# Making the softmax row maxima of an eight-head attention half a phase ahead, in query halves

## The edit

The maxima of a group are made by query halves. Each half has 32 matmuls ("m" for the first half, "a" for the second), its own transpose ("T", "t"), its own row transfer of 16x128 values, and its own part of Q. One of them is made per step: in each phase first the last 22 of the present group's second half, then the next group's first half, then 10 of the next group's second half. The other side units, the weighing of V, the statistics and the factors of the group norm get new steps; the factors' matmuls go into the bank of "t", and the statistics are made one piece at a time. The stacks are sent one phase earlier in program order. The number of maxima, scores and other matmuls stays the same.

```diff
-        M_AT = (6, 58)
-        HOLES = [(35, 38)]
-        XN_AT = 12
-
-        HALVES_AT = {"v": (0, 1), "w": (3.5, 5), "K": (28, 29.3), "Q": (30.6, 31.9), "p": (14.5, 17.5, 20.5, 23.5),
-                     "z": (34.9, 2.9)}
+        EARLY = 10
+        LAG = 3
+        ROWS = QUADH * NT // 2
+
+        XN_AT = (32, 34, 36, 36)
+        BN_AT = (8.5, 10.5, 12.5, 14.5)
+
+        SIDE_AT = [{"v": (9, 13), "w": (21.5, 26), "K": (15.5, 31), "Q": (39.5, 41)},
+                   {"v": (8.5, 15), "w": (20, 27), "K": (41, 44), "Q": (46, 53), "p": (12.5, 28.5, 36, 56)}]
+        Z_AT = (39, 8)
+        FIRST_AT = {"k": (0.1, 0.2), "q": (0.3, 0.4), "v": (1, 1.1), "w": (2, 2.1), "K": (8, 10), "Q": (12, 14)}
+        W3_AT = 28
...
-        def side_units(g, first):
-            halves = dict(HALVES_AT)
-            if g == 0 and first:
-                halves |= {"k": (0.5, 0.5), "q": (0.6, 0.6), "v": (1, 1), "w": (2, 2)}
-            if g == 1:
-                halves["s"] = (2.4, 2.4)
-            if g == 0 or first:
-                del halves["p"]
-            units = [(u, at, i) for u, ats in halves.items() for i, at in enumerate(ats)]
-            if first:
-                units = [x for x in units if x[0] != "z" or g == 1 and x[2] == 0]
-            n = QUADH * NT * 2
-            spacing = (M_AT[1] - M_AT[0] - sum(b - a for a, b in HOLES)) / n
-            for i in range(n):
-                at = M_AT[0] + i * spacing
-                for a, b in HOLES:
-                    at += (b - a) * (at > a)
-                units.append(("m", at, i))
-            units.append(("T", M_AT[1] + 1.5, 0))
+        def side_units(g, first=False, last=False):
+            early, late = (0 if last else EARLY), (0 if first and g == 0 else 2 * ROWS - EARLY)
+            tiles = ([("late", a) for a in range(2 * ROWS - late, 2 * ROWS)]
+                     + [("first", a) for a in range(0 if last else 2 * ROWS)] + [("late", a) for a in range(early)])
+            if first and g == 0:
+                halves, step = FIRST_AT, 1
+                ats = [6 + i for i in range(len(tiles))]
+            else:
+                halves, step = dict({} if last else SIDE_AT[g]), STEPS / (4 * ROWS)
+                halves["z"] = Z_AT
+                if first:
+                    del halves["p"]
+                ats = [(i + 0.5) * step - 1 for i in range(len(tiles))]
+            units = [(u, at, i) for u, at_halves in halves.items() for i, at in enumerate(at_halves)]
+            if first and g:
+                units = [x for x in units if x[0] != "z" or x[2] == 0]
+            for (kind, a), at in zip(tiles, ats):
+                units.append(("a" if kind == "late" else "m", at, a))
+                if a == 2 * ROWS - 1:
+                    units.append(("t" if kind == "late" else "T", at + (LAG + 0.01) * step, 0))
             return sorted(units, key=lambda x: x[1])
...
-        WEIGH = [(0, 13), (1, 13), (2, 18), (3, 18), (4, 26), (5, 26), (6, 33), (7, 33)]
+        WEIGH = [(0, 11), (1, 11), (2, 17), (3, 17), (4, 23), (5, 28), (6, 34), (7, 34)]
...
-            QS = sb("QS", [PART, 2, QUADH, N], F32R, stage)
+            QS = sb("QS", [PART, 2, 2, QUADH, HALF], F32R, stage)
...
-                        elif u == "m":
-                            q, tile, h = i // (2 * NT), i // 2 % NT, i % 2
-                            if i % (2 * NT) == 0:
+                        elif u in "am":
+                            q, tile, h = i // NT, i // 2 % (NT // 2), i % 2
+                            group = p if u == "a" and place and i >= EARLY else g
+                            if u == "m" and i % NT == 0:
                                 stacks_filled(e, G, [q])
-                            mm = e.matmul(full, QS[0:STACK, g, q, tile * PART:(tile + 1) * PART],
-                                          KS[0:STACK, g, q, h * HALF:(h + 1) * HALF], start=True, stop=True)
-                        elif u == "T":
-                            all_taken(place, r, k)
-                            mm = e.transpose(full[0:QUADH * NT, 0:PART], MX[:, :], ident[:, :])
+                            mm = e.matmul(full, QS[0:STACK, group, int(u == "a"), q, tile * PART:(tile + 1) * PART],
+                                          KS[0:STACK, group, q, h * HALF:(h + 1) * HALF], start=True, stop=True)
+                        elif u in "tT":
+                            maxima = [j for j, (name, _, a) in enumerate(UNITS[place]) if (name, a) == ("a" if u == "t" else "m", 2 * ROWS - 1)]
+                            all_taken(place, r, maxima[0] + 1)
+                            mm = e.transpose(full[0:ROWS, 0:PART], MX[:, ROWS * (u == "t"):ROWS * (u == "t") + ROWS], ident[:, :])
+                            if u == "t" and norm is not None:
+                                e.wait_ge(stat_done, norm + 1)
+                                for c in range(CT):
+                                    mm = e.matmul(full[:, PART + 2 * c:PART + 2 * c + 2], gmat[:, :], GST[:, c, :], start=True, stop=True)
...
-                        wait(e, row_dma, (P + 1) * 16)
                         for s in range(STEPS):
                             h, j, q = s // (NT * QUADH), s // QUADH % NT, s % QUADH
+                            if s % HALF_STEPS == 0:
+                                wait(e, row_dma, (2 * P + h + 1) * 16)
                             wait(e, exp_done, STEPS * P + s - (1 if p == 0 and s < 2 else SCORE_BANKS - 1))
                             e.matmul(score_bank(s, p), KS[0:STACK + 1, p, q, j * PART:(j + 1) * PART],
-                                     QS[0:STACK + 1, p, q, h * HALF:(h + 1) * HALF],
+                                     QS[0:STACK + 1, p, h, q, :],
...
-                        elif u == "T":
-                            wait(e, row_dma, G * 16)
-                            e.tensor_scalar(MROW[:, :], full[0:QUADH * NT, 0:PART], -1.0, None,
+                        elif u in "tT":
+                            if u == "t" and norm is not None:
+                                e.tensor_copy(MV[:, :, :].rearrange("p t k -> p (t k)"), full[:, PART:PART + 2 * CT])
+                            wait(e, row_dma, (2 * G if u == "T" else 2 * P + 1) * 16)
+                            e.tensor_scalar(MROW[:, :], full[0:ROWS, 0:PART], -1.0, None,
                                             ALU.mult).then_inc(vec_free, 1)
...
-                            events.append((-1, 0, 0, "stats"))
+                            events += [(at, 0, k, "stats") for k, at in enumerate(BN_AT)]
                         for _, _, k, what in sorted(events):
                             if what == "stats":
-                                wait(e, xn_done, CT * norm)
-                                norm_statistics(e, batch(norm_b)).then_inc(mean_done, 1)
+                                if k == 0:
+                                    wait(e, xn_done, CT * norm)
+                                e.bn_stats(BST[:, k // 2, k % 2, :], batch(norm_b)[:, k // 2, k % 2 * HALF:(k % 2 + 1) * HALF])
+                                if k == 2 * CT - 1:
+                                    e.drain()
+                                    for t in range(CT):
+                                        last = e.bn_aggr(MV[:, t, :], BST[:, t, :, :].rearrange("p a b -> p (a b)"))
+                                    last.then_inc(mean_done, 1)
...
-                            events += [(XN_AT + 3 + 2 * c, 0, "x", c) for c in range(CT)]
+                            events += [(at, 0, "x", i) for i, at in enumerate(XN_AT)]
                         if layers[0] != layers[1]:
-                            events.append((XN_AT, 0, "weights", 0))
+                            events.append((W3_AT, 0, "weights", 0))
...
-                        if norm is not None and P is not None:
-                            squares(e, norm)
-                            factors(norm, place, r, layers[2])
...
                                 if norm is not None and h == 0 and j == 3:
-                                    input_low(norm, norm_b, layers[2])
-                                if layers[0] != layers[1] and h == 0 and j == 3:
+                                    squares(e, norm)
+                            if norm is not None and h == 0:
+                                factors(norm, place, r, layers[2])
+                                input_low(norm, norm_b, layers[2])
+                                if layers[0] != layers[1]:
                                     e.wait_ge(w3_high, 1)
                                     e.tensor_tensor(WL[:, :, :], w3_staged, WH[:, :, :].bitcast(F32),
                                                     ALU.subtract).then_inc(w3_split, 1)
-                            if G is not None and h == 0:
+                            if G is not None and h == 1:
...
+                    def maxima(G, h):
+                        e.wait_ge(vec_free, units_taken(G + h, "Tt"[h]))
```

(103 more changed lines are left out.)

25 lines of the change are left out of this document (11 added, 14 removed).

## The program it belongs to

```python
def layer(x, gn_w, gn_b, qkv_w, qkv_b, proj_w, proj_b, residual):   # L2: residual = xn, L3: residual = x
    xn = group_norm(x, 32, eps=1e-5) * gn_w + gn_b                  # (4, 256, 1024)
    qkv = einsum('oc,bct->bot', qkv_w, xn) + qkv_b
    q, k, v = split(qkv.reshape(4 * 8, 96, 1024), 3, axis=1)
    weight = softmax(einsum('bct,bcs->bts', q * s, k * s), axis=-1) # s = 32 ** -0.25
    a = einsum('bts,bcs->bct', weight, v).reshape(4, 256, 1024)
    return residual + einsum('oc,bct->bot', proj_w, a) + proj_b
```

## The kernel as it stood

| what | value |
|---|---|
| median time of three runs | 1786.18 us |
| time of the profiled execution | 1780.42 us, its span 1778.6 us |
| TensorE busy over the span | 1635.6 us (92%) |
| VectorE busy | 1042.0 us (59%) |
| ScalarE busy | 903.9 us (51%) |
| GpSimd busy | 990.9 us (56%) |
| one reduction of a maxima block, VectorE (L1102) | 681 ns, x1024 |
| one exponential, ScalarE (L1212) | 607 ns, x1024 |
| one add of PR into PA, GpSimd (L1259) | 4576 ns, x160 |

### One profiled run, no edit

One profiled execution on the slowest core, in us unless ns is written; L12 is line 12 of the kernel. 1 busy time (PEld: TensorE's weight loads), 2 busy tenths in 40 slices (PEclk: granted clock), 3 DMA queues, 4 the chain that ended last, 5 costly groups with the idle time before them and its releaser, 6 DMA issues.

```text
span 1778.6 us, 25007 instructions
## 1 busy us (share of the span) xinstructions
PE 1635.6 (92%) x8222; PEld 1004.7 (56%) x8222; DVE 1042.0 (59%) x1640; ACT 903.9 (51%) x1488; POOL 990.9 (56%) x394
## 2 busy tenths in 40 slices
PE   4888969999996899999999999999999999999987
PEld 2767758888884554554544545545455454454532
DVE  3665646455443776666765767567666576656621
ACT  3444415344341265565655666556556555555653
POOL 1222303122131187776886778678777687757785
PEclk7999989999997699999999999999999999999999
DMA  4000000000003113113031130330312303033000
GB/s 146 19 18 18 1 1 1 1 1 1 18 1 78 36 37 72 31 43 74 1 72 39 35 90 0 72 72 7 72 25 49 79 20 72 13 85 73 1 25 24
DMA packets 25085, 67.60 MB, mean 38 GB/s; under 512 B 7216, under 2 KB 9072, under 8 KB 24944
## 3 DMA queue, kind: packets, MB, share of 16 engines
q1 hardware_dynamic: 24944, 65.82, 15.1%
HBM read 7.82 MB, written 4.19 MB: 7 GB/s over the span
## 4 chain that ended last, share of the span: by engine, by line
PE 48%; DVE 8%; issue 4%; POOL 3%; DMA 2%; ACT 1%; SPq 1%; DVEq 0%; POOLq 0%; ACTq 0%
PE psO L954 12%; PE psD L89 11%; PE psD L1022 10%; PE psA L1049 7%; DVE BNS L1102 6%; PE psD L966 5%; POOL PA L1259 3%; PE psO L1049 3%; DMA QS<-MROW 2%; ACT PR L1212 1%; DVE sums_turned L1079 1%; DVE A L1083 1%; SPq L1286 1%; SPq L1288 0%; DVE A L1085 0%
## 5 line engine op out<-in xcount | busy, mean ns | idle before, releaser
L1102 DVE TENSOR_REDUCE BNS<-psD 128x1 f32<-128x512 f32 x1024 | 631.1, 681 | 180.7 <-PE psD L1022 180.6
L1259 POOL TENSOR_TENSOR PA<-PA,PR 128x2048 f32<-128x2048 f32 x128 | 585.7, 4576 | 14.2 <-ACT PR L1212 2.0
L1212 ACT ACTIVATE PR<-psA 128x512 f32<-128x512 f32 x688 | 396.3, 607 | 324.7 <-PE psA L1049 281.6
L1022 PE MATMUL psD<-KS,QS 96*128 96x512 f32 x1024 | 420.6, 445 | 17.3 <-DMA QS<-SL 10.8
L1049 PE MATMUL psA<-QS,KS 97*128 97x512 f32 x688 | 294.9, 437 | 40.6 <-DMA QS<-MROW 19.3
L1022 PEld LDWEIGHTS psD<-KS,QS 96*128 96x128 f32 x1024 | 198.9, 194 | 139.5 <-DVE BNS L1102 92.3
L1212 ACT ACTIVATE PR<-psO 128x512 f32<-128x512 f32 x336 | 203.8, 607 | 143.7 <-PE psO L1049 141.4
L680 POOL TENSOR_SCALAR P<-P,RS 128x1024 f32<-128x1024 f32 x64 | 71.8, 1122 | 360.1 <-DVE RS L398 360.1
L954 PE MATMUL psO<-PR,V 128*32 128x512 f32 x2048 | 246.4, 598 | 0.0
L1049 PEld LDWEIGHTS psA<-QS,KS 97*128 97x128 f32 x688 | 128.7, 190 | 179.6 <-issue 97.6
L1259 POOL TENSOR_TENSOR PA<-PR 128x2048 f32<-128x2048 f32 x32 | 146.4, 4576 | 146.1 <-PE psD L1022 127.6
(11 more groups left out here) (146 smaller groups left out, 2062.9 us busy)
## 6 DMA issues: line engine op xcount, KB each, us to landing
KS<-SH SPq DMA_DIRECT2D x128, 128.0 KB, 2.4
QS<-SH SPq DMA_DIRECT2D x128, 128.0 KB, 2.4
KS<-SL SPq DMA_DIRECT2D x64, 128.0 KB, 2.4
QS<-SL SPq DMA_DIRECT2D x64, 128.0 KB, 2.4
X<-x SPq DMA_DIRECT2D x4, 1024.0 KB, 9.2
out<-X SPq DMA_DIRECT2D x4, 1024.0 KB, 4.5
XN<-w SPq DMA_DIRECT2D x2, 768.0 KB, 8.5
KH<-KL SPq DMA_DIRECT2D x8, 128.0 KB, 2.3
```

The costliest lines, as they stand in the source:

```text
L1022: mm = e.matmul(full, QS[0:STACK, g, q, tile * PART:(tile + 1) * PART], KS[0:STACK, g, q, h * HALF:(h + 1) * HALF], start=True, stop=True)
L1102: top = e.tensor_reduce(MXH[:, h, q, tile:tile + 1], full, AX.X, ALU.max)
L1212: e.activation(PR[:, J % 4, (s % QUADH) * HALF:(s % QUADH + 1) * HALF], score_bank(s, p), ACT.Exp, scale=scale).then_inc(exp_done, 1)
L1259: e.tensor_tensor(PA[:, :], PR[:, (J - 1) % 4, :] if j == 1 else PA[:, :], PR[:, J % 4, :], ALU.add).then_inc(sum_done, 1)
```

## Timing with the edit

Run time went down by 3.3%.

The changed kernel takes 1725.79 us (median of four runs, 1720.04 to 1731.05) against 1785.74 us of the kernel before on the same chip: a ratio of 0.9665, 95% interval 0.964 to 0.969. That is 60 us less. The profiled execution took 1731.05 us, the slowest of the four, with a span of 1729.3 us. The profiled execution of the kernel before took 1780.42 us. So the two traces lie only 49 us apart, and parts of the gain that are read from them add up to 49 us and not to 60.

What follows compares the result with a forecast made beforehand. It took TensorE's in-order stream and the waits in it as the bound. Minus 65 us for waits, minus 13 for the opening, plus 3 for the last phase, plus 14 for factors: minus 61, 1725 us, range 1694 to 1756.

Steps and rivals of the forecast that it cites:

- Three waits removed, 4.3 us in each of 15 phases: At phase starts and behind sums: early row, one maximum a step and spread projections take 65 us off.
- VectorE's backlog: After each sum VectorE is away 2.6 us, then works off ten reductions in 6.06 us; one a step needs 0.62 us.
- the spreading: Projections spread over a phase fill the steps between on TensorE; no size of its own, within 4.3 us a phase.
- The opening gains 13 us: Before the first phase 42 instead of 64 maxima are made: 22 of 0.6 us, 13 us less.
- The last phase costs 3 us: A transpose, a row transfer and 22 maxima added there, mostly in idle TensorE: 3 us more.
- Factors come late, 2 us in seven phases: Normalisation factors behind five GpSimd adds come later than ScalarE asks at step 32: 14 us back.
- The way to slower: Factors hold ScalarE 6 us in seven phases, stack transfers the key projection 5 us in every phase: 1810 us; slower 0.07.

## Looking back

### Why the prediction was right in its total, and where its steps missed

The forecast was 1725 us (1694 to 1756), the measured time 1725.79 us. That the two meet within 1 us is luck: the terms below missed by up to 30 us and made up for each other.

**The main cause is the rate of the maxima, with the early row second.** Put back from 1.0 to 1.3 a step in the new kernel, with the row still early, the maxima took it from 1725.8 to 1770.3 us (ratio to the old kernel 0.9913 against 0.9665): 44 of the 60 us. The other 15 us are the row: with the row's wait taken out of the old kernel, and nothing else, it took 1768.2 against 1783.1 us (0.992). The two roads meet at nearly the same time, so these two parts add up to the whole. They are not prices that hold everywhere: a row made as late as possible in the new kernel cost 49 us, and the four output groups put back into the first half of a phase cost 12 (1738.0 us), while two of them moved out of it in the old kernel brought nothing (1791.9 against 1786.2 us). A reduction is 0.68 us of VectorE, and at 1.3 a step ten of them stood back to back behind a sum. TensorE's weight loads waited 92.3 us for reductions then, 14.4 us with one a step, and 48.7 us once the dense order was back. The clock is no part of the gain: over phases 0 to 14 the mean granted clock was 0.99 in the old kernel and 0.98 in the new one.

**A lower rate alone does not do it.** In the old kernel without the row's wait, spreading the maxima at 1.15 a step with no hole behind the sums cost 20 us (1787.9 against 1768.2 us). TensorE stood 1.29 us behind a sum in each phase, in most with a clock of 0.5 behind it, and 14.6 us in all before the transposes. That the new order stays clear of this through the projections standing behind the sums was a guess that fell: with them moved 4 to 6 steps later TensorE waited 28.0 us for VectorE behind the sums, and the kernel took 1729.6 us, 4 us more. Why the old order suffers and the new one doesn't stays open; the old one has to fit all 64 maxima, the transpose and the row into one phase, and the new one doesn't.

**Three waits removed, 4.3 us in each of 15 phases: the sum nearly held, its parts did not.** The forecast put 3 us of the 4.3 on the row (2 of waiting, 1 of low clock), which is 45 us in 15 phases and leaves 20 for VectorE's backlog and the spreading. The runs gave 15 and 44: the larger cause was taken for the smaller one. The 2 us were read from 29.7 us of waits before 16 phases, but only 19.3 us of them ended with the row. The other 10.4, at three phase starts, stayed (10.0 us) when the kernel no longer waited for a row; what holds TensorE there the profile doesn't show. The microsecond of low clock was not there to be won: a clock of 0.50 stood behind only 5 of these 15 starts in the old kernel, and the mean clock did not rise. Where TensorE does stand 3 us the mechanism is real: with the row made late in the new kernel, a wait of 2.92 us was followed by 6.8 us at a clock of 0.50.

**Where the gain fell.** Less the 14 us that were to come back for the late factors, the forecast had 51 us for phases 0 to 14, and the two traces show 50 (from the first exponential of phase 0 to that of the last phase, 1038.8 us now and 1088.7 before). These traces are 49 us apart in all, where the medians are 60 apart. The seven even phases (2 to 14), which also hold norm and output, gave 6.1 us each, and the seven odd ones (1 to 13) 0.9.

**The odd phases gave little, because GpSimd holds their second half.** The next phase's first exponential waits for the last of the half's five adds, and the first add waits for the sums' matmul over the blocks of the half before. GpSimd in the second half of phase 7, which begins at 1127.94 us, and ScalarE at the start of phase 8, kernel after:

```profile
1136.28 4.62 POOL L1268 TENSOR_TENSOR PA<-PR 128x2048 f32<-128x2048 f32 x1 [9.28 <-PE psD L969]
1142.04 18.80 POOL L1268 TENSOR_TENSOR PA<-PA,PR 128x2048 f32<-128x2048 f32 x4 [1.14 <-ACT PR L1226]
```

```profile
1160.92 1.09 ACT L1226 ACTIVATE PR<-psA 128x512 f32<-128x512 f32 x2 [3.57 <-POOL PA L1268]
```

The adds end at 1160.84 us and the phase begins at 1160.92. It was so before too, at the same boundary:

```profile
1168.77 18.71 POOL L1259 TENSOR_TENSOR PA<-PA,PR 128x2048 f32<-128x2048 f32 x4
```

```profile
1187.56 0.60 ACT L1212 ACTIVATE PR<-psA 128x512 f32<-128x512 f32 x1 [3.08 <-POOL PA L1259]
```

With four of five adds made over half their columns (the sums then lack the rest), the new kernel took 1690.7 us and its odd phases 63.6 instead of 68.6 us. The prediction read the limit from TensorE's load alone and never laid GpSimd's chain of five adds against a half phase. An add over 2048 columns took 4.58 us. The Trainium skill, "GPSIMD Engine Reference", section 3.1, gives 4497 ns for an add of that size, and the trace agrees with it.

The first halves of the odd phases moved both ways and came out even: those of phases 3, 11 and 13 got 2.2 to 3.1 us shorter, and those of phases 1, 5 and 9 got 2.2 to 4.4 us longer, as their key projections now wait for the stack transfers.

**"The opening gains 13 us": mis-sized.** It gained 6.4 us (first exponential at 614.7, then 608.3 us).

**"The last phase costs 3 us": mis-sized.** From its first to its last exponential it grew from 49.3 to 56.5 us. The 22 late maxima are not hidden there. Which engine charges for them was not tried.

**Factors come late, 2 us in seven phases: the mechanism held, at 1.3 us.** ScalarE stood before the exponential at step 32, where it asks for the factors, in all eight phases that have them: 5.0 us in phase 0 and 1.1 to 1.6 us in each of the seven even ones, 9.0 us together. Each time this exponential begins within 0.4 us of the factors' last instruction on GpSimd, also in the five phases for which the profile names an older event. The factors then also delay what GpSimd does behind them, the low part of the normalised input, which it can split only when ScalarE has made it. GpSimd's waits for it, kernel after:

```profile
POOL XL L1245 <- ACT SL L1166: 25.3, 10, 4.3
POOL XL L1245 <- ACT X L1166: 15.0, 6, 4.2
```

**Second halves that were to stay the same grew.** The second half of an even phase got 2.5 us longer, 18 us in seven phases, beside the 14 that were forecast. Half of it, 9.7 us, lies in phases 2, 10 and 12 (34.2 to 34.6 us before, 37.6 after), at whose end TensorE has the three waits that the profile doesn't explain; GpSimd's adds used to end as late as these waits, and now the adds are done over 3 us earlier. So part of this only moved here out of phases 3, 11 and 13. Another 5.3 us lie in phase 6 (34.1 to 39.4 us), where GpSimd splits the last layer's weights behind the factors and starts its adds after that. The other three phases got 0.7 to 1.0 us longer. The outputs and key projections that moved into these halves may have a part in it, which was not measured.

**The way to slower did come, small.** The prediction feared key projections held 5 us in every phase by the stack transfers. They cost ScalarE 12.9 us in four phases. Its figure of 1810 us does not follow from its own terms either: 42 us for the factors and 80 us for the projections, less 45 us for the row and 10 us for opening and last phase, end near 1850 us.

### What to carry to other kernels

Give a helper engine its work at an even rate that it can hold per step, before looking at its share of busy time: VectorE was 59% busy in the new kernel with the dense order, and that order charged 44 us. Before you count what a removed wait will bring, look at which event ended each of its waits: here a third of the 29.7 us stayed when the row was no longer waited for. Look too at what else ends at the same moment; a second engine's chain of adds held most phase starts. An idle stretch of 3 us in an in-order stream, with the low clock behind it, cost 4.5 us where the stream was full and 1.3 us where it had slack, and waits of 0.9 us behind the sums cost next to nothing.

### What the runs showed of the hardware that was not expected

- In the old kernel without the row's wait and with the maxima spread, a stall of 1.29 us on TensorE was followed, 0.7 us later, by a granted clock of 0.50 for 6.8 us. Such a dip stood behind twelve of fifteen stalls of that length, and the kernel's mean clock was 0.941 against 0.960. It is not so everywhere: in the kernel before TensorE stood 1.1 to 1.3 us at eight phase starts and its clock stayed at 1.00.
- The transfer of the row of maxima landed 1.8 us (median) after its issue at 16x128 values, and 2.1 us at 32x128. The Trainium skill, "DMA: Bandwidth & Descriptors", section "Anatomy of one DMA — SWDGE (gpsimd) path", puts a nearly constant 2.0 us under a transfer of that path; these were issued from SyncE, and their times lie around it. Halving the row saved 0.3 us; starting it earlier hid the rest.
